# Ten scatter transfers of a mixture-of-experts phase tied to the scans of a state recurrence, and the step product two tiles earlier

**Profile.** One profiled execution on the slowest core, in us unless ns is written; L12 is line 12 of the kernel. 1 busy time (PEld: TensorE's weight loads), 2 busy tenths in 40 slices (PEclk: granted clock), 3 DMA queues, 4 the chain that ended last, 5 costly groups with the idle time before them and its releaser, 6 DMA issues. The chain is left out here.

```text
span 1072.9 us, 34731 instructions
## 1 busy us (share of the span) xinstructions
PE 914.0 (85%) x13676; PEld 859.2 (80%) x13676; DVE 729.0 (68%) x1463; ACT 769.8 (72%) x1275; POOL 499.3 (47%) x385
## 2 busy tenths in 40 slices
PE   3889999999999999999999951899969579899930
PEld 2778998999989989989999841899969469899830
DVE  6699988988998898889889743432459759410202
ACT  5689998988999889989888640544465356598831
POOL 5475755564655555555646116512328170043423
PEclk8799999999999999999999965899999679899975
DMA  8300000000000000000000041313201012023211
GB/s 261 114 2 5 20 3 22 3 3 22 3 3 22 3 22 3 3 23 2 3 22 2 2 177 39 102 54 83 54 26 33 3 40 58 13 66 97 61 55 42
DMA packets 43131, 42.13 MB, mean 39 GB/s; under 512 B 5600, under 2 KB 37344, under 8 KB 42848
## 3 DMA queue, kind: packets, MB, share of 16 engines
q1 hardware_dynamic: 38880, 31.51, 9.7%
q0 software_dynamic: 4096, 8.40, 2.8%
HBM read 25.60 MB, written 14.29 MB: 37 GB/s over the span
## 5 line engine op out<-in xcount | busy, mean ns | idle before, releaser
L557 ACT ACTIVATE Pr<-SC,cur_nesc,cur_esc 128x1024 f32<-128x1024 f32 x256 | 309.9, 1211 | 33.8 <-PE SC L417 17.3
L654 DVE TENSOR_TENSOR Pl<-Pr 128x1024 f16<-128x1024 f32 x224 | 287.5, 1302 | 44.8 <-ACT Pr L557 43.0
L416 PE MATMUL SC<-QK 128*128 128x256 f16 x1024 | 238.8, 274 | 1.0 <-ACT QK L539 1.0
L417 PE MATMUL SC<-QK 128*128 128x256 f16 x1024 | 238.9, 274 | 0.0
L442 PE MATMUL OP<-V,Pr 128*128 128x65 f16 x2048 | 214.4, 192 | 5.9 <-DVE Ob L676 5.8
L444 PE MATMUL OP<-V,Pr 128*128 128x64 f16 x2048 | 215.2, 195 | 0.0
L446 PE MATMUL OP<-V,Pl 128*128 128x65 f16 x2048 | 214.0, 191 | 0.0
L442 PEld LDWEIGHTS OP<-V,Pr 128*128 128x128 bf16 x2048 | 191.0, 97 | 12.6 <-issue 8.2
L444 PEld LDWEIGHTS OP<-V,Pr 128*128 128x128 bf16 x2048 | 190.0, 97 | 2.5
L446 PEld LDWEIGHTS OP<-V,Pl 128*128 128x128 f16 x2048 | 190.6, 99 | 0.0
L789 POOL TENSOR_TENSOR stk<-nrm,stk 128x512 f16<-128x512 f32 x64 | 75.2, 1175 | 147.6 <-DVE stk L636 147.6
(11 more groups left out here) (191 smaller groups left out, 2176.6 us busy)
## 6 DMA issues: line engine op xcount, KB each, us to landing
ys<-yb SPq DMA_DIRECT2D x92, 64.0 KB
xg<-xs SPq DMA_DIRECT2D x12, 384.0 KB, 4.0
wst<-in_up SPq DMA_DIRECT2D x8, 512.0 KB
xs<-zero SPq DMA_DIRECT2D x2, 1472.0 KB
scratch<-in_up SPq DMA_DIRECT2D x1, 2304.0 KB, 8.4
wd<-in_wd SPq DMA_DIRECT2D x4, 576.0 KB, 10.9
wd<-in_wd SPq DMA_DIRECT2D x4, 512.0 KB
QK<-in_wqkv SPq DMA_DIRECT2D x4, 384.0 KB, 7.4
```

The costliest lines, as they stand in the source:

```text
L416: eng.matmul(out, QK[:, b, 1, key:key + P], rhs, start=True, stop=False)
L417: mm = eng.matmul(out, QK[:, b, 2, key:key + P], rhs, start=False, stop=True)
L557: eng.activation(Pr[:, n % PB, :, :], SC[s % 2][:, :, :], ACT.Exp, bias=cur_nesc[:, b:b + 1], scale=cur_esc[:, b:b + 1]).then_inc(s_exps, 1)
L654: eng.tensor_tensor(Pl[:, n % PB, :, :].rearrange("p a b -> p (a b)"), pr, high(pr)[:, 1::2], ALU.subtract).then_inc(s_low_probs, 1)
```

**Old kernel.**

| | us |
|---|---|
| median of 3 runs | 1067.99 (1067.62 to 1071.31) |
| the profiled execution: time, span | 1074.72, 1072.9 |
| TensorE busy in the span | 914.0 (85%) |
| VectorE, ScalarE, GpSimd busy | 729.0, 769.8, 499.3 |
| granted TensorE clock at 858 to 872, 872 to 889, 889 to 905, 905 to 921 us (share of full speed) | 0.71, 0.80, 1.00, 1.00 |
| TensorE busy in the same stretches | 11.35 of 14, 11.85 of 17, 15.61 of 16, 15.51 of 16 |
| ScalarE: four exponentials of batch 1 in a row, from 871.62 us | 4.63 |
| TensorE: one state product (16 matmuls), from 878.99 us; the next, from 884.34 us | 3.62; 1.95 |
| TensorE: the sorted tiles and the rest behind 921 us, up to its end | 102.23 busy of 115 |
| behind TensorE's end, gathers and the last norm | 37 |

**Task.**

```python
x = L0_attn_x
x = _layernorm(x + _L0_attn_ref(x, ...))    # attention, 16 heads
x = _layernorm(x + _L0_ffn_ref(x, ...))     # 8 experts, 2 of them per token
x = _layernorm(x + _L1_attn_ref(x, ...))    # state recurrence
x = _layernorm(x + _L1_ffn_ref(x, ...))     # 8 experts, 2 of them per token, and a shared one
...
# _L1_attn_ref: 16 states per channel, over the 1024 tokens
dt = jax.nn.sigmoid(xf @ dt_w.T + dt_b) * (DT_MAX - DT_MIN) + DT_MIN
def step(s, inp):
    xt, dtt = inp
    expA = jnp.exp(dtt[..., None] * A)
    s = expA * s + (dtt * xt)[..., None] * b
    y = jnp.einsum('bcd,cd->bc', s, c)
    return (s, y)
# _L1_ffn_ref
for e in range(E):
    out = out + _mlp(flat, w_fc[e], w_proj[e]) * combine[:, e:e + 1]
out = out + _mlp(flat, shared_fc, shared_proj)
```

**Change tried.** The step product of batch 1, with the tanh and the first four exponentials behind it, moves from behind unit 49 to behind unit 47. The first six transfers of phase 2's scatter are as before; transfer `6 + m` now waits for scan `m` of batch 1, so that the last one waits for scan 9.

```diff
-STEP_1 = SHARED_0 + 3
+STEP_1 = SHARED_0 + 1
+AT_ONCE = 6
...
                         if first is not None:
 
                             wait(eng, s_gate_products, first + TB * k + i)
+                        elif TB * k + i >= AT_ONCE:
+
+                            eng.wait_ge(s_states, DS + TB * k + i - AT_ONCE + 1)
                         eng.indirect_dma_start(
...
-            scatter(0)
+            scatter(0, -2 * TB)
             scatter(1, -3)
```

**Estimate beforehand.** The second batch's recurrence was taken to bound the stretch. A first sorted tile 2.2 us later plus 2.9 for half-speed products gave 5.1, and some 0.7 for a smaller gain: 1073.8 us, range 1069.0 to 1078.0.

**Effect.** The edit cost 0.76% of the run time.

| | us |
|---|---|
| before, median of 5 runs | 1067.99 (1067.10 to 1071.31) |
| after, median of 5 runs | 1076.28 (1075.20 to 1078.46) |
| ratio, 95% interval | 1.0076 (1.0060 to 1.0093) |
| profiled execution of after: time, span | 1075.20, 1073.5 |

The change makes the kernel 8.3 us slower. The spans of the two profiled executions differ by 0.6 us only, because the profiled execution of before took 1074.72 us, 6.7 more than the median. So the stretch is compared with a second trace of the unchanged kernel too (1069.10 us, span 1067.3), shown with the experiments. Times are best counted from the start of batch 0's first shared tile: 858.50 us in after, 860.57 in the first trace of before and 859.48 in the second.

The account below looks back on a forecast made before the run.

Parts of the forecast that it names:

- the last transfer comes too late: Phase 2's scatter: released by scan 9, it ends behind scan 10; first sorted tile at about 907.2, 2.2 us later.
- spreading the transfers lets the scans run 8 us earlier: Strongest way to a time not slower: batch 1's scans freed of late starts, TensorE's gap hidden or warm; about 1067 us.
- The clock: TensorE behind the wait for the first sorted tile: some 6 us idle, next products at half speed, 2.9 us.
- The earlier step product gains: Batch 1's step product, two tiles earlier: less idle time, faster state product, about 4.2 us; scan 9 ends at 898.8.
- The slack: Sorted rows before phase 2's first sorted tile: the scatter has some 16 us to spare; the waits spend more.
- The doubt of 0.7: Last term of the sum: some 0.7 us added for a start of the scans that gains less.

**Why the direction and the waits were right and the gain was not.**

The prediction was 1073.8 us, slower by 5.8; measured were 1076.28, slower by 8.3.

**The main cause, foreseen: the last transfer comes too late.** The first sorted tile of phase 2 is the first work of TensorE on the rows that GpSimd's 16 transfers scatter. It needs the load of these rows, the load needs all 16 transfers, and the last transfer now waits for scan 9, the tenth of batch 1's 16 scans on VectorE. In the kernel before, the tile follows the state product of that same scan, and the rows are there by then. The prediction put the tile 8.4 us behind the end of scan 9 (3.0 for the transfer under scan 10, 1.3 to the load, 4.1 to landing). Measured were 7.83: the loads went out 4.28 us after scan 9, the tile started 3.55 us later. The 3.0 us were right in size, but not in how they come about: the transfer started 1.12 us after scan 9, because the one before it still held GpSimd, and took 1.88 us. From scan 4 on each transfer lasts until a scan is over, so they go one per scan and one behind the other. In an undisturbed execution of the kernel before, the tile starts 2.01 us after scan 9. With the waits alone the kernel took 1076.93 us, ratio 1.0060 (1.0042 to 1.0079); with the last transfer released by scan 5 in place of scan 9 the loss was gone, at 0.9978 (0.9962 to 0.9994). The way out that the prediction named, that spreading the transfers lets the scans run 8 us earlier, did not come: scan 9 ended 36.73 us after the first shared tile with the waits and 36.72 without them, the step product early in both.

**The clock, foreseen, a little too dear.** TensorE idles 5.68 us ahead of the tile, and the work behind it runs at the lower level for a while. The prediction had 2.9 us for it, the traces show 2.4, 1.8 and 1.1. With matmuls in the idle time the granted clock of the 8 us behind it rose from 0.60 to 1.00.

**The step that failed: "The earlier step product gains", 4.2 us.** It gains 0.3 us at most: scan 9 ends 36.73 us after the first shared tile (895.23 - 858.50) and not 37.05 (896.53 - 859.48) as in a second trace of the unchanged kernel, and with the waits alone, the step product in its old place, it ends at 36.72 too. Where the lower clock lasted through the earlier step product, in two traces, scan 9 ended only 38.5 us after the first shared tile. Alone the earlier step product gave a ratio of 0.9999 (0.9987 to 1.0011). The prediction took an idle time of 5.23 us and a state product at the lower clock, 3.62 in place of 1.95 us, for the kernel's own, and counted 2.4 + 1.7 as the gain (4.1, where it wrote 4.2). Both belonged to the one execution that was profiled: in the second trace they are 2.45 and 1.95 us. The first trace's chain held a piece of 1.45 us at 875.24 that no engine accounts for, just ahead of that product; VectorE and ScalarE had three waits in the stretch that no engine of this core ended, and none of the seven other traces has one. Its time of 1074.72 us against a median of 1067.99 was there to be read beforehand. What the move does in the traces is to trade one idle time for another: 2.45 us ahead of the fourth shared tile's down product, which stood behind scan 0, become 2.77 ahead of the fifth tile, which stands behind the four exponentials. Scan 0 starts 1.3 us earlier (10.09 us after the first shared tile, not 11.37), but scan 4 only 0.3 us (23.18, not 23.52): its exponential follows the last shared tile on ScalarE.

**The slack.** The "some 16 us" by which the rows were early came from the same trace. In the second one the loads go out at 885.54 and the tile starts at 898.54, 13.0 us later; with 4.2 us to landing, 8.8 are left.

**The sum.** Against the second trace of before, the first sorted tile comes 5.50 us later (44.56 against 39.06 us after the first shared tile) and the second another 2.40: 7.90 of the 8.3 us. With the predicted gain of 4.2 replaced by 0.3, the prediction's own terms give 8.4 - 2.0 - 0.3 + 2.9 = 9.0. The doubt of 0.7 that it added for a smaller gain was too little. That 5.8 came as near to 8.3 as it did is in part luck: a gain 3.9 us too large was partly made up for by that 0.7, by a way from scan 9 to the tile that was 0.6 us too long, and by a cost of the clock that was 0.5 us or more too high.

**What to carry to other kernels.**

A transfer may wait as long as its load still lands before the first reader would start anyway: take the end of the event that it waits for, add the transfer, the load's issue and the landing, here 7.8 us, and compare with the reader's own start, here 2.0. Where transfers follow one another on one engine, the end of the one before counts as well, here 1.1 us after the event. If it falls short on TensorE, the idle time costs the clock behind it too, here 1.1 to 2.4 us behind 5.5 to 5.7 us of idle time. And before an idle time is booked as a gain, look whether the profiled execution's own time is that of the median, and whether the chain has pieces of an unknown queue just ahead of it.

**What the runs showed of the hardware.**

One execution of a program differs from the next by several microseconds on a single core: ten runs of the kernel with the step product alone went from 1065.91 to 1071.84 us. Part of it goes with the granted clock: with ten transfers at once and six waiting, the five runs whose mean granted clock was 0.929 to 0.931 took 1065.85 to 1066.42 us, and the five with 0.921 to 0.926 took 1069.03 to 1071.63. The first trace of before, 1074.72 us at 0.927, has another visible cause, waits that no engine of its core ended: 3.99 us of its chain at 739.98, and three among the shared tiles. At the first shared tile it was 1.09 us behind the second trace, at the first sorted tile 6.49, so most of it came among the shared tiles. The clock can also differ at one place of the program: behind the same 4.09 us of idle time, the first 12 us of the shared tiles had a mean granted clock of 0.87 in one trace of the changed kernel and 0.64 in the other, the step product's four matmuls took 1.98 us in the one and 3.78 in the other, and scan 4 started 23.18 us after the first shared tile in the one and 24.97 (885.96 - 860.99) in the other. What makes the clock rise earlier or later in one execution than in the next isn't settled here.
